# Long pieces for local table rows, other PSUM banks for their transposes, and outputs of two rounds moved to ScalarE

## The diff under test

It does three things. Tables 3 to 7's local halves and the copy `x_src` are moved through `node_rows` in place of `edge_rows`, and the column `own` numbers the rows to match. The transposes of the local rows of h1 and h2 go to the banks `x2T` and `xT` in place of `h1` and `h2`, with waits to match. In rounds 3 and 7 ScalarE makes the outputs of both tiles (`alone_out`), and VectorE makes only their scales and shifts, those of the pair before between the two scans.

```diff
-        def edge_rows(t, g, base=0):
-            return t[bass.ds(g * C + base, C), :].rearrange("(j p) d -> p j d", p=P)
-        def node_rows(t, g):
-            return t[bass.ds(g * C, C), :].rearrange("(p j) d -> p j d", j=J)
+        def edge_rows(t, g):
+            return t[bass.ds(g * C, C), :].rearrange("(j p) d -> p j d", p=P)
+        def node_rows(t, g, base=0):
+            return t[bass.ds(g * C + base, C), :].rearrange("(p j) d -> p j d", j=J)
...
+        local_bank = ("x2T", "xT")
...
-                transfer(sp, edge_rows(x_src, 2 * k + b), g_src[b][:, :, :], put_xs[b])
+                transfer(sp, node_rows(x_src, 2 * k + b), g_src[b][:, :, :], put_xs[b])
...
-                        rows_of = edge_rows(x_src, 2 * part.K + b) if part.first == SRC else \
+                        rows_of = node_rows(x_src, 2 * part.K + b) if part.first == SRC else \
...
-                        transfer(sp, edge_rows(table[6], t, E), loc[2][b][:, :, :], put_l3[b])
+                        transfer(sp, node_rows(table[6], t, E), loc[2][b][:, :, :], put_l3[b])
...
-                        to = edge_rows(table[7], t, E) if part.third == SRC else node_rows(out, t - 2 * PAIRS)
+                        to = node_rows(table[7], t, E) if part.third == SRC else node_rows(out, t - 2 * PAIRS)
...
-                            transfer(sp, edge_rows(table[t], m, E), buf[:, :, :], put_loc[b])
+                            transfer(sp, node_rows(table[t], m, E), buf[:, :, :], put_loc[b])
...
                     wait(pe, f"h{i}_sb", m0 + b)
-                    to_rows(f"h{i}", (h1T, h2T)[i - 1][b]).then_inc(s[f"loc{i}_ps"], 1)
+                    if b:
+                        wait(pe, f"loc{i}_sb", m0)
+                    elif i == 1:
+                        wait(pe, "x2_T_sb", m0 + 1)
+                    else:
+                        wait(pe, "x_T_sb", m0 + 3)
+                    to_rows(local_bank[i - 1], (h1T, h2T)[i - 1][b]).then_inc(s[f"loc{i}_ps"], 1)
...
-            def normed_b(k):
-
-                wait(act, "e_shift", k)
-                wait_dma(act, put_e[1], 7 * PAIRS + k, LOAD)
+            def alone_out(r, k, b):
+
+                wait(act, "e_scl3" if r == 3 else "e_shift", 2 * k + b)
+                wait_dma(act, put_e[b], r * PAIRS + k, LOAD)
                 for j in range(J):
-                    i = f(e_out[1][:, j, :], e2[1][:, j, :], ACT.Identity,
-                          bias=e_nb[:, j:j + 1], scale=e_sc[1][:, j:j + 1])
+                    if r == 3:
+                        i = f(e_out[b][:, j, :], e2[b][:, j, :], ACT.Copy, scale=e_sc[b][:, j:j + 1])
+                    else:
+                        i = f(e_out[b][:, j, :], e2[b][:, j, :], ACT.Identity,
+                              bias=e_nb[b][:, j:j + 1], scale=e_sc[b][:, j:j + 1])
                 i.then_inc(s["e_rdy"], 1)
...
                     edge_1(A)
-                    if r == 7 and part.before():
-                        normed_b(k - 1)
+                    if part.before():
+                        alone_out(r, k - 1, A)
                     edge_1(B)
+                    if part.before():
+                        alone_out(r, k - 1, B)
                     edge_2(r, k, A)
                     edge_2(r, k, B)
...
                     scan(A)
+                    for b in range(2):
+                        if not isinstance(k, int):
+                            edge_rows_2(r, k - 1, b)
                     scan(B)
-                    for b in range(2):
-                        if r in ALONE and not isinstance(k, int):
-                            edge_rows_2(r, k - 1, b)
                     edge_rows_1(A)
                     edge_rows_1(B)
```

More of the change, by code:

```diff
@@ L210, in gnn_kernel @@
         e_sc = pair_of("e_sc", [P, J])
-        e_nb = sb("e_nb", [P, J])
+        e_nb = pair_of("e_nb", [P, J])
         e_out_all = pair_of("e_out", [128, J, D])
@@ L246, in gnn_kernel @@
             "u_step z_step z_step2 u_step2 u_var u_std u_scl x_out_rdy loc1_ps loc1_sb loc2_ps loc2_sb v_rdy "
-            "e_T e_self_T e_dT_sb scan self_add e_rows e_mean e_ps_free e_var e_std e_rdy e_shift e_w e_vv "
+            "e_T e_self_T e_dT_sb scan self_add e_rows e_mean e_ps_free e_var e_std e_rdy e_shift e_scl3 e_w e_vv "
             "step0 step3 step7 step8 root_T root_cut root_put root_in lane_set diag "
@@ L625, in _ @@
                       allow_small_or_imprecise_dtypes=True).then_inc(s["setup_pool"], 1)
-            pool.iota(col["own"][:, :], pattern=[[P, T]], base=E, channel_multiplier=1,
+            pool.iota(col["own"][:, :].rearrange("p (g j) -> p g j", j=J), pattern=[[C, 2 * PAIRS], [1, J]], base=E,
+                      channel_multiplier=J,
                       allow_small_or_imprecise_dtypes=True).then_inc(s["setup_pool"], 1)
@@ L833, in x_to_cols @@
                     wait(pe, "x_T_sb", n - 1)
+                    if r < 3 and b == 0 and part.second:
+                        wait(pe, "loc2_sb", n - 3 if part.third in (SRC, None) else 2 * PAIRS - 1)
                     if r in (1, 4) and b == 0 and isinstance(k, int):
@@ L851, in x2_to_cols @@
                     wait(pe, "x2_T_sb", m - 1)
+                    if r < 3 and b == 0:
+                        wait(pe, "loc1_sb", m - 1 if part.third in (SRC, None) else 2 * PAIRS - 1)
                     wait(pe, "x2_rdy", m)
@@ L859, in gcn1 @@
                     wait(pe, "h1_sb", m - 1)
-                    if r < 3:
-                        wait(pe, "loc1_sb", m - 1 if part.second == SRC else 2 * PAIRS - 1)
                     wait(pe, "x2_T_sb", m)
@@ L870, in gcn2 @@
                     wait(pe, "h2_sb", m - 1)
-                    if r < 3:
-                        wait(pe, "loc2_sb", m - 1 if part.second == SRC else 2 * PAIRS - 1)
                     wait(pe, "h1_sb", m)
@@ L1135, in local @@
                         wait_dma(act, put_loc[b], part.K - 1, 3 * LOAD)
-                        f(flat(loc[i - 1][b]), ps[f"h{i}"][0:P, :], ACT.Copy).then_inc(s[f"loc{i}_sb"], 1)
+                        f(flat(loc[i - 1][b]), ps[local_bank[i - 1]][0:P, :], ACT.Copy).then_inc(s[f"loc{i}_sb"], 1)
                 def h3_rows(b):
@@ L1243, in finish @@
                 late(Parts(r, PAIRS - 1 + (DRAIN if r == 6 else 0)))
-                if r == 7:
-                    normed_b(PAIRS - 1)
+                if r in ALONE:
+                    alone_out(r, PAIRS - 1, 0)
+                    alone_out(r, PAIRS - 1, 1)
                 radial(r)
@@ L1531, in edge_rows_2 @@
                 v.reciprocal(e_rs[b][:, :], e_sd[b][:, :]).then_inc(s["e_vv"], 1)
-                dve.wait_ge(s["e_vv"], 2 * nth + 1)
+                vv = {0: 2 * g, 3: 4 * PAIRS + g, 7: 6 * PAIRS + 2 * g}[r]
+                dve.wait_ge(s["e_vv"], vv + 1)
                 if r == 0:
                     wait(dve, "cnt_inv", k)
[L1535 to L1542, removed]
+                scaled = v.tensor_tensor(e_sc[b][:, :], e_rs[b][:, :],
+                                         cols({0: "dv1", 3: "c3", 7: "f7"}[r], g), ALU.mult)
+                if r == 3:
+                    scaled.then_inc(s["e_scl3"], 1)
+                    return
+                scaled.then_inc(s["e_vv"], 1)
+                dve.wait_ge(s["e_vv"], vv + 2)
+                if r == 7:
+                    v.scalar_tensor_tensor(out=e_nb[b][:, :], in0=e_mv[b][:, :, 0], scalar=-1.0,
                                            in1=e_sc[b][:, :], op0=ALU.mult, op1=ALU.mult
                                            ).then_inc(s["e_shift"], 1)
-                else:
-                    v.tensor_tensor(e_out[b][:, :, :], e2[b][:, :, :], bc(e_sc[b][:, :]), ALU.mult
-                                    ).then_inc(s["e_rdy"], 1)
+                    return
+                wait_dma(dve, put_e[b], K, LOAD)
+                v.tensor_tensor(e_out[b][:, :, :], e2[b][:, :, :], bc(e_sc[b][:, :]), ALU.mult
+                                ).then_inc(s["e_rdy"], 1)
             def body0(k):
@@ L1850, in result @@
                     wait_dma(dve, put_fin[b], k - 1, 16 * J)
-                    dve.wait_ge(s["e_vv"], 12 * PAIRS + g + 1)
+                    dve.wait_ge(s["e_vv"], 10 * PAIRS + g + 1)
                     normed(e_out[b], e2[b], e_mv[b], e_rs[b]).then_inc(s["e_rdy"], 1)
```

## The computation

```python
x = _layernorm(x + _L0_gnn_ref(x, W, b, src, dst, 100000))          # mean over neighbours, then @ W
x = _layernorm(x + _L1_gnn_ref(edge_index, x))                      # 3 propagations, averaged
x = _layernorm(x + _L2_gnn_ref(x, W1, b1, W2, b2, W3, b3, edge_index))  # 3 GCN layers and a propagation
x = _layernorm(x + _L3_gnn_ref(x, edge_attr_3, edge_weight, src, dst, 100000, ...))  # messages per edge

def _propagate(h, src_a, dst_a, norm, n):
    return jax.ops.segment_sum(h[src_a] * norm[:, None], dst_a, num_segments=n)
```

## Where the time went without the edit

| what | value |
|---|---|
| time, median of 3 | 4006.18 us (3997.16 to 4008.76) |
| profiled execution: its time, its span | 4007.15 us, 4005.3 us |
| busy share: TensorE, VectorE, ScalarE, GpSimd | 71%, 76%, 52%, 56% |
| round 1: edge outputs of tile A, first and last start | 637.9 to 1059.9 us (25) |
| round 3: output scales, first and last start | 1494.3 to 1844.2 us (50) |
| round 7: VectorE's outputs of tile A, first and last start | 3152.6 to 3469.5 us (25 tiles, 4 instructions each) |
| one output multiply in round 3 (125x512) | 691 ns on VectorE |
| one output row block in round 7 (125x128) | 342 ns on VectorE (A), 478 ns on ScalarE (B) |

### Profiler output for the unedited kernel

How to read it: one execution, slowest core, us unless ns; L and a number is a source line. 1 busy time by engine, 2 the same in 40 slices (tenths; PEclk the granted TensorE clock), 3 DMA queues, 4 the chain that set the end, 5 groups by cost and what they waited for, 6 DMA issues and landing times.

```text
span 4005.3 us, 79256 instructions
## 1 busy us (share of the span) xinstructions
PE 2824.9 (71%) x16452; PEld 2201.1 (55%) x16452; DVE 3044.4 (76%) x10179; ACT 2083.0 (52%) x5343; POOL 2225.8 (56%) x2217
## 2 busy tenths in 40 slices
PE   3677768888888862326999899989999332366665
PEld 3666666666566642224776676767677222245454
DVE  6888784777678967775888588877888788676776
ACT  1111125777689961214787677777777555311111
POOL 4777764444355645552555355544554556477776
PEclk9887778999999985556999999999999655577777
DMA  4455447999887879995555555555555566433332
GB/s 97 137 146 138 135 120 154 228 230 238 200 157 153 153 145 166 180 172 146 166 162 169 141 159 165 161 151 146 168 161 159 138 151 158 115 100 99 98 98 78
DMA packets 839621, 604.85 MB, mean 151 GB/s; under 512 B 90945, under 2 KB 754161, under 8 KB 839456
## 3 DMA queue, kind: packets, MB, share of 16 engines
q1 hardware_dynamic: 769136, 461.46, 40.4%
q0 software_dynamic: 70400, 142.50, 21.1%
HBM read 348.97 MB, written 256.46 MB: 151 GB/s over the span
## 4 chain that ended last, share of the span: by engine, by line
DVE 32%; issue 18%; POOL 12%; PE 11%; ACT 9%; DMA 8%; SPq 6%; DVEq 2%; ACTq 1%; POOLq 0%
DVE run L1608 6%; SPq L303 5%; POOL g_src L641 5%; POOL out_dram L696 4%; DVE u_st L1509 4%; DVE v_sb L1652 3%; DVE v_sb L1649 3%; DMA loc<-table 3%; POOL g_dst L641 2%; PE ps_e L815 2%; DVE z_st L1509 2%; DMA table<-loc 2%; ACT e_out L1045 2%; DVE u_mv L1512 2%; ACT x_out L1045 2%
## 5 line engine op out<-in xcount | busy, mean ns | idle before, releaser
L641 POOL DMA_INDIRECT g_src<-table,index_slot_or_local x1000 | 992.4, 992 | 922.6 <-PE ps_e L718 534.3
L641 POOL DMA_INDIRECT g_src<-table,index_slot_or_zero x600 | 617.6, 1029 | 617.7 <-PE ps_e L718 226.0
L1608 DVE TENSOR_TENSOR_SCAN run<-mask,run,ps_e 128x500 f32<-128x500 f32 (+1 forms) x250 | 313.2, 1253 | 241.5 <-PE ps_e L718 213.7
L1045 ACT ACTIVATE x_out<-v_sb,u_nb,u_rs 125x128 f32<-125x128 f32 x1000 | 413.0, 502 | 0.0
L723 PE MATMUL ps_r<-ident,run 128*125 128x128 f32 x400 | 92.5, 369 | 364.2 <-DVE run L1608 364.1
L863 PE MATMUL ps_h<-x2T,w_gcn 128*128 128x500 f32 x500 | 265.6, 613 | 95.7 <-ACT x2T L1045 48.5
L723 PEld LDWEIGHTS ps_r<-ident,run 128*125 128x125 f32 x400 | 73.4, 252 | 413.0 <-DVE run L1608 401.3
L874 PE MATMUL ps_h<-h1T,w_gcn 128*128 128x500 f32 x500 | 258.7, 599 | 53.8 <-ACT h1T L1045 29.0
L729 PEld LDWEIGHTS ps_h<-w_gcn,h2T 128*125 128x125 f32 x2000 | 257.8, 190 | 68.3 <-issue 63.4
L718 PE MATMUL ps_e<-ident,g_src 125*128 125x125 f32 x1200 | 216.5, 311 | 108.9 <-DMA g_src<-table,index_slot_or_local 80.5
L729 PEld LDWEIGHTS ps_z<-w_sage_self,xT 128*125 128x125 f32 x2000 | 254.9, 191 | 37.1 <-issue 34.5
(11 more groups left out here) (283 smaller groups left out, 7455.0 us busy)
## 6 DMA issues: line engine op xcount, KB each, us to landing
table<-e_out SPq DMA_DIRECT2D x400, 224.0 KB
g_dst<-table SPq DMA_DIRECT2D x300, 224.0 KB
x_in<-in_x_dram SPq DMA_DIRECT2D x200, 224.0 KB
out_dram<-x_out SPq DMA_DIRECT2D x200, 224.0 KB
table<-loc SPq DMA_DIRECT2D x150, 224.0 KB
loc<-table SPq DMA_DIRECT2D x150, 224.0 KB
g_src<-table,index_slot_or_local POOLq DMA_INDIRECT x1000
work<-in_dst_ext_dram SPq DMA_DIRECT2D x50, 250.5 KB
```

Source lines behind the costliest of these rows:

```text
L641: pool.indirect_dma_start(out=dst[:, j, :], out_offset=None, in_=src, in_offset=bass.IndirectOffsetOnAxis(ap=index[:, j:j + 1], axis=0)).t ...
L1045: return nc.scalar.activation(out_, in_, func, bias=bias, scale=scale)
L1608: v.tensor_tensor_scan(run[b][:, :], mask[:, bass.ds(g * C, C)], ps[e_bank(r, b)][:, 0:C], run[1 - b][:, C - 1:C], ALU.mult, ALU.add).then ...
```

## Timing with the edit

The kernel now needs 0.68% more time.

The changed kernel takes 4028.83 us (median of 6, 4021.37 to 4046.34) against 4006.82 us before: a ratio of 1.0068 (95% interval 1.0048 to 1.0088), so it is slower by some 0.7%. The ratios here are those of the fast runs on record, and not quotients of the two medians. The profiled execution spans 4020.2 us.

The account below looks back on a forecast made before the run. Transfers were taken to bound round 1, and a loop through stores and loads round 7 after the change. Minus 45, plus 37 and minus 3 us sum to minus 11 us: 3995 us, range 3958 to 4030 us.

Parts of the forecast that it names:

- price for round 7: Round 7: ScalarE's order closes a loop of 14.8 us per pair against 13.2, plus 37 us.
- the gain of round 1: Round 1, local tables: transfers bound the 17.6 us pair; 1.8 us times 25 is saved, minus 45 us.
- TensorE's floor: Round 1: TensorE's 14.1 us of work per pair, at the 90.74% of rounds 4 to 6, gives 15.6 us.
- the bound: Round 1: the DMA bound falls to about 16 us per pair, TensorE's floor is 15.6 us; expected to be reached.
- the long pieces: Round 1: six of seven transfers per pair go from 512-byte to 2-KB pieces, saving 0.27 us each.
- the freed banks of h1 and h2: Round 1: local rows no longer hold these banks, so the bound is expected to be reached; no separate size.
- Round 3: VectorE loses two multiplies of 0.69 us, but DMA is busy 0.95 of the time: minus 3 us.
- strongest way to the other side: Long pieces save transfers little, round 1 gains only 15 us, round 7's loop costs its full 37 us: about 4028 us.

Follow-up runs that it names:

- the long pieces alone: Kernel before with only the long pieces and the row numbering they need, banks and outputs as before: 3969.84 us in one execution beside 3989.22 us before.

## Looking back

### Why the prediction was wrong, though its price for round 7 was right

**The main cause of the outcome is round 7, and it was forecast.** The prediction said that moving the outputs of A to ScalarE closes a loop (output of B, its store, the loads issued behind it, their landing, the products and outputs of the next pair) of 14.8 us per pair against 13.2, plus 37 us (its own product, 1.6 us times 24, is 38). The changed kernel measured 14.9 us and 39.6 us more. With round 7 alone put back, the kernel took 3991.64 us, a ratio of 0.9978 to the kernel before in place of 1.0068. With only SyncE's order changed, so that loads no longer stand behind the store of B, round 7 took 12.4 us per pair and the kernel 3968.93 us (0.9930), with ScalarE's work as it was. So the loop through the loads, and not ScalarE's added work, costs the time. That 14.8 and 14.9 agree so closely is in part luck: in one pair of the trace the way from B's output to the next product took 7.3 us (forecast 6.65), and the products and outputs 7.9 us (forecast 8.2).

The trace shows the blocked list plainly. The buffer of A was free when A's products ended at 3248.04 us, but its next load was issued at 3255.11 us, after the wait for B's output that ended at 3253.45. The Trainium skill (DMA: Bandwidth & Descriptors, section "Anatomy of one DMA — SWDGE (gpsimd) path") says that DMA engines do not wait on semaphores, and that the issuing sequencer does so before it dispatches. It says so beside the path that GpSimd issues; on SyncE's list the trace agrees: 7 us between the free buffer and the issue, and the wait is gone when the order changes.

**The step that failed is the gain of round 1.** The prediction let the pair fall from 17.6 us to about 15.8, minus 45 us, because transfers bound it and TensorE's floor was put at 15.6 us; "I expect that the bound is reached". The pair took 17.1 us, a gain of 0.5 us, or 12 us in round 1. The transfers did shrink: the long pieces took 2.1 us of hardware-queue time off a pair (forecast 1.6). Two terms stood at nothing in the prediction, and by the traces they kept the pair from the bound:

- *The wait for the landing of a store.* In the changed kernel ScalarE waited 34.3 us of 250 for the landing of local stores before it could refill their buffers, in one pair 2.77 us, and TensorE stood still for 1.85 us behind that. Pairs at the full granted clock took 16.96 us in the mean. With a second buffer for the h3 rows that wait fell to 4.6 us, and pairs at the full clock took 15.70 us; with five stores cut to a quarter of their bytes they took 15.98 us. So single pairs reach the bound, at that clock.
- *TensorE's clock.* The floor of 15.6 us was taken from rounds 4 to 6, where the granted clock is 1.00. With the second buffer 14 of 21 pairs held a stretch at a lower clock, in one of them 0.51 for 3 us after TensorE had stood still for 0.55 and 1.37 us; these pairs took 18.02 us in the mean. With small stores 15 of 21 pairs were of that kind and took 17.22 us. So over the whole round the mean pair stayed at 17.0 us with the second buffer, and at 16.7 us with small stores at a DMA share of 0.61.

The two are read from the traces of these runs, by sorting pairs by their clock; no run kept the clock up with the wait removed, and why the clock falls more often then is open. That transfers bound round 1 before fits the runs but isn't isolated: with a second buffer in the kernel before, the pair stayed at 17.5 us with the DMA engines full (1.01), and the granted clock fell there too, from 0.98 to 0.95.

**The banks gave nothing that shows.** The prediction counted on the freed banks of h1 and h2 to reach the bound. With the long pieces alone, in one execution, round 1 took 16.9 us per pair, no more than with the banks moved as well. Whether the banks would pay once the wait for landing is gone was not tried.

**Round 3 came as forecast.** Minus 3 us was forecast, since DMA was busy 0.95 of the time; the stage went from 349.9 to 348.2 us, though VectorE's share fell from 79% to 70%. With the long pieces alone, outputs as before, one execution had 340.6 us, so a difference of 1.7 us is within the scatter.

**The sum.** 37 us up was right. The rest, 48 us down with round 3, was some 9 us, by the kernel with round 7 put back. That turns minus 11 us into some 28 us more; the ratio of 1.0068 is 27 us, and the two medians differ by 22 us. The prediction's strongest way to the other side (round 1 gains only 15 us, round 7 costs all its 37: about 4028 us) met the number partly by luck: both sizes came near, but its reason, that long pieces save transfers little, did not hold, as they saved more than forecast.

### What to carry to other kernels

When work moves to another engine, follow its output to the store, and see what stands behind that store in the issuing engine's list: loads queued behind it enter the loop, and issuing them ahead of the store was worth more here (1.4%) than the whole change. When a saturated resource is relieved, ask which buffer has to land before it is filled again, and take the floor of an engine together with the clock that it ran at. A mean per pair that doesn't move is no proof that an edit did nothing: here two effects of 1 us and more stood against each other, and only the pairs sorted by granted clock showed it. A bank borrowed to shed a wait brings the waits of its owner.

### What was not expected of the hardware

The long pieces cut the hardware queue's busy time by 17% for the same bytes (12.4 to 10.3 us per pair), but moved no more than 242 GB/s in round 1 against 233 before. And TensorE's granted clock was lower where a wait had been eased: over 750 to 1000 us of round 1 it was 0.98 in the changed kernel and 0.99 with the long pieces alone, but 0.94 with the h3 stores issued first, 0.93 with two buffers for their rows and 0.92 with small stores. In 2400 to 2500 us of the kernel before, within rounds 4 to 6 and with TensorE busy 91% of the time, it was 1.00.
